# The rotation's exponential on both halves of the partitions, and two scatters per token tile over blank rows

### Which function is being tuned?

```python
# stage 1: a rotation per image in a 64-wide subspace
U, _ = qr(P)                                   # 288 x 64
v = silu(cond) @ W.T + b                       # 2016 angles per image
A[:, iu, ju], A[:, ju, iu] = v, -v             # skew, 64 x 64, one per image
R = expm(A)
z = x @ U
x = x + (z @ R - z) @ U.T
# stage 2: a transformer block with adaptive norms
mod = silu(cond) @ w_adaln + b_adaln           # shifts, scales and gates
h = modulate(layernorm(x)); x = x + g_msa * (attention(h, 16 heads) @ w_proj + b_proj)
xf = modulate(layernorm(x))
top-2 of 4 experts per token, softmax of the two logits -> cw
moe = sum_e cw[:, e] * (gelu(xf @ w1[e] + b1[e]) @ w2[e] + b2[e])
out = x + g_mlp * moe
```

### What was edited?

- The exponential's tiles become 128 partitions by 4 images by 64: images 0 to 3 lie on the lower 64 partitions, 4 to 7 on the upper. The products are as many as before, and alternate between the halves.
- The squarings begin at step 33, the first with both of its halves in that step, and still end with step 63. The second and third part of the polynomial's products move a step on.
- GpSimd rounds `w_qkv` and six of the late expert weight pieces after the first squaring's results, not right after the flags.
- ScalarE stores `slot_scratch` full of blank rows (token number 4096, all else zero) in 32 pieces of 512 rows, one in each step from 24 to 55.
- Each tile of 128 tokens is scattered twice, for its two experts, and not four times. The two places are made by a maximum and a sum over the masked ranks. The adding scatter skips numbers that are out of bounds.

```diff
+BLANK_AT = tuple(range(24, 56))
-SQ0 = 32
+SQ0 = 33
+NQ = NB // 2
+def halves_at(k):
+    if k == SQ0:
+        return ((0, 0), (0, 1))
+    return (((k - SQ0 + 1) // 2, (k - SQ0 + 1) % 2),) if SQ0 < k < SQ0 + 2 * NSQ - 1 else ()
...
-        Ab = sb("Ab", [D, NB, D], F32, a)
+        Ab = sb("Ab", [128, NQ, D], F32, a)
...
# SyncE
-            sp.dma_start(Ab[:], up_d.rearrange("b i j -> i b j")).then_inc(S["up_in"], 16)
+            for g in range(2):
+                sp.dma_start(Ab[g * D:(g + 1) * D], up_d[g * NQ:(g + 1) * NQ].rearrange("b i j -> i b j")).then_inc(S["up_in"], 16)
...
# GpSimd, constants
-            link(pool.iota(back[:], ...
-            link(pool.iota(base[:], ...
+            link(pool.memset(pay[:], 0.0))
+            link(pool.memset(pay[:, 0, PI:PI + 1].bitcast(I32), REG))
...
# GpSimd, before it rounds w_qkv
+            pool.wait_ge(S["sq_ready"], 2)
             pool.wait_ge(S["ld_wq"], 64)
             pool.tensor_copy(wqh[:, 0:2, :], wqr[:, 0:2, :]).then_inc(S["wq_split"], 1)
...
# GpSimd, scatter(i)
                 for t in range(NT):
-                    for e in range(NE):
-                        pool.indirect_dma_start(out=xs_d, out_offset=bass.IndirectOffsetOnAxis(ap=idx[:, t, e:e + 1], axis=0),
+                    for k in range(2):
+                        pool.indirect_dma_start(out=xs_d, out_offset=bass.IndirectOffsetOnAxis(ap=idx[:, t, k:k + 1], axis=0),
                                                 in_=pay[:, t, :], in_offset=None, bounds_check=NE * REG - 1)\
                             .then_inc(S["scat"], 16)
...
# ScalarE, side(k)
+                if k in BLANK_AT:
+                    n = BLANK_AT.index(k)
+                    if n == 0:
+                        act.wait_ge(S["const"], 2)
+                    act.dma_start(xs_d[n * T:(n + 1) * T, :].rearrange("(r p) c -> p r c", p=128),
+                                  bc(pay[:, 0:1, :], [128, NT, PW])).then_inc(S["blank"], 16)
...
# VectorE, one squaring
-                flag = bc(fsb[:, :, t:t + 1].bitcast(mybir.dt.int32), [D, NB, D])
+                flag = bc(fsb[:, :, t:t + 1].bitcast(mybir.dt.int32), [128, NQ, D])
                 for dst, src in ((RR, bank[2]), (RT, bank[3])):
-                    v.copy_predicated(dst[:], flag, view8(src)).then_inc(S["sq_ready"], 1)
+                    v.copy_predicated(dst[:], flag, view(src)).then_inc(S["sq_ready"], 1)
...
# VectorE, places(i)
-                v.tensor_tensor(idf[:], msk[:], back[:, i], ALU.mult).then_inc(S["masked"], 1)
-                v.tensor_tensor(idf[:], base[:, i], idf[:], ALU.subtract).then_inc(S["masked"], 1)
-                v.tensor_tensor(idx[:], ranks, idf[:], ALU.add).then_inc(S["idx"], 1)
+                for t in range(NT):
+                    v.scalar_tensor_tensor(idf[:, t, :], first[:], float(HALF), ranks[:, t, :], ALU.mult, ALU.add).then_inc(w, 1)
+                v.scalar_tensor_tensor(idf[:], idf[:], 1.0, msk[:], ALU.add, ALU.mult).then_inc(w, 1)
+                v.tensor_reduce(spot[:, 0, :], idf[:], AX.X, ALU.max).then_inc(w, 1)
+                v.tensor_reduce(spot[:, 1, :], idf[:], AX.X, ALU.add).then_inc(w, 1)
+                v.tensor_scalar(idx[:, :, 0], spot[:, 0, :], 1.0, None, ALU.subtract).then_inc(S["idx"], 1)
+                v.scalar_tensor_tensor(idx[:, :, 1], spot[:, 1, :], -1.0, spot[:, 0, :], ALU.add, ALU.subtract).then_inc(S["idx"], 1)
...
# TensorE
             def products(dst, lhsT, rhs, done):
-                for b in range(NB):
-                    last = mm(dst[0:D, b * D:(b + 1) * D], lhsT[:, b, :], rhs[:, b, :], start=True, stop=True)
+                for b in range(NQ):
+                    for g in range(2):
+                        p = slice(g * D, (g + 1) * D)
+                        last = mm(dst[p, b * D:(b + 1) * D], lhsT[p, b, :], rhs[p, b, :], start=True, stop=True)
                 last.then_inc(done, 1)
```

More of the change, by code:

```diff
@@ L64 @@
 LATE = (7, 8)
+MASKED = 13
+BLANK_AT = tuple(range(24, 56))
 PS_UPT, PS_RST, PS_FS, PS_A2, PS_A3, PS_A4, PS_H1, PS_H2, PS_RT = range(1, 10)
@@ L69 @@
 SKEW_DONE, ROWSUM_DONE, FLAGS_DONE, SCALED_DONE, B2_DONE, H1_DONE, R_DONE = range(1, 8)
-UP_DONE, DIAG_DONE = range(1, 3)
+UP_DONE, DIAG_DONE = 1, 3
 def vf_step(piece):
@@ L124, in build @@
         rank = sb("rank", [128, NT, NE])
-        back = sb("back", [128, NB, NT, NE])
-        base = sb("base", [128, NB, NT, NE])
         tid = sb("tid", [128, NB, NT], I32)
@@ L172, in build @@
         Cm = sb("Cm", [D, D], F32, a)
-        UT = sb("UT", [D, C], F32, a)
+        UT = sb("UT", [128, C], F32, a)
         sT = sb("sT", [CH + 1, NCH, NB], F32, a)
@@ L181, in build @@
         vf = sb("vf", [NB, D * D], F32, a)
-        bUs = sb("bUs", [D, D], F32, a)
-        Ab = sb("Ab", [D, NB, D], F32, a)
[L184 to L198, removed]
+        bUs = sb("bUs", [128, D], F32, a)
+        I2 = sb("I2", [128, D], F32, a)
+        Ab = sb("Ab", [128, NQ, D], F32, a)
+        A2 = sb("A2", [128, NQ, D], F32, a)
+        A3 = sb("A3", [128, NQ, D], F32, a)
+        A4 = sb("A4", [128, NQ, D], F32, a)
+        Bk = sb("Bk", [128, NQ, D], F32, a)
+        RR = sb("RR", [128, NQ, D], F32, a)
+        space = sb("space", [D, 1472], F32, a)
+        RT = sb("RT", [128, NQ, D], F32, a)
+        L = sb("L", [128, NQ, D], F32, a)
+        rs = sb("rs", [128, NQ], F32, a)
+        nrm = sb("nrm", [NQ, 2, 2], F32, a)
+        pw = sb("pw", [NQ, 2, NSQ], F32, a)
+        fs = sb("fs", [NQ, 2, NSQ + 1], F32, a)
+        fq = sb("fq", [NQ, 2, NSQ], F32, a)
+        dg = sb("dg", [NQ, 2, NQ, NSQ + 1], F32, a)
+        fsb = sb("fsb", [128, NQ, NSQ + 1], F32, a)
+        spare = sb("spare", [D, 2917], F32, a)
         Gs = sb("Gs", [D, NB, C], F32, a)
@@ L222, in build @@
         idf = sb("idf", [128, NT, NE], F32, ab)
-        idx = sb("idx", [128, NT, NE], I32, ab)
+        spot = sb("spot", [128, 2, NT], F32, ab)
+        idx = sb("idx", [128, NT, 2], I32, ab)
         QF = sb("QF", [128, 2, T], F32, ab)
@@ L293, in build @@
  gl_ps lgc top g_exp cw_ready
- masked rt_ps idx scat cnt_ps table
+ masked rt_ps idx scat blank cnt_ps table
  w_free w_hi w_lo m1_ps gelu ghi glo m2_ps eb_in eg sadd csel xt_ps xt_hi xt_lo apart""".split()
@@ L405, in wait_apart, with view @@
             engine.sem_inc(S["apart"], 1)
+        def view(b):
+            return b[:, 0:NQ * D].rearrange('p (b j) -> p b j', b=NQ)
         def vf_cols(n):
@@ L519, in load_pay @@
                 if not fixed(i, 0):
-                    wait_apart(sp, S["scat"], i * (NT * NE * 16))
+                    wait_apart(sp, S["scat"], i * (NT * 2 * 16))
                 for t in range(NT):
@@ L666, in _ @@
             load_weights(0, 0, first_expert, (0,))
-            sp.wait_ge(S["scat"], NB * NT * NE * 16)
+            sp.wait_ge(S["scat"], NB * NT * 2 * 16)
             first_row = slot_row(0)
@@ L717, in _ @@
             link(pool.memset(modt[:], 0.0))
+            link(pool.tensor_tensor(I2[:], ident[:, 0:D], ident[:, D:128], ALU.add))
             link(pool.tensor_scalar(halved[:], ident[0:D, 0:D], 0.5, None, ALU.mult))
@@ L769, in _ @@
                 split_unit(n, n)
-            pool.wait_ge(S["up_in"], 32)
-            pool.wait_ge(S["ld_bU"], 16)
-            pool.tensor_tensor(Ab[:], Ab[:], bc(bUs[:].unsqueeze(1), [D, NB, D]), ALU.add).then_inc(S["expm_pool"], 1)
+            pool.wait_ge(S["up_in"], 48)
+            pool.wait_ge(S["ld_bU"], 32)
+            pool.tensor_tensor(Ab[:], Ab[:], bc(bUs[:].unsqueeze(1), [128, NQ, D]), ALU.add).then_inc(S["expm_pool"], 1)
             pool.wait_ge(S["expm_dve"], FLAGS_DONE)
-            pool.tensor_tensor(dg[:], bc(ident[0:NB, 0:NB].unsqueeze(2), [NB, NB, NSQ + 1]),
-                               bc(fs[:].unsqueeze(1), [NB, NB, NSQ + 1]), ALU.mult).then_inc(S["expm_pool"], 1)
+            for g in range(2):
+                pool.tensor_tensor(dg[:, g], bc(ident[0:NQ, 0:NQ].unsqueeze(2), [NQ, NQ, NSQ + 1]),
+                                   bc(fs[:, g].unsqueeze(1), [NQ, NQ, NSQ + 1]), ALU.mult).then_inc(S["expm_pool"], 1)
+            pool.wait_ge(S["sq_ready"], 2)
             pool.wait_ge(S["ld_wq"], 64)
@@ L790, in _ @@
             pool.wait_ge(S["sq_ready"], 2 * NSQ)
-            pool.tensor_tensor(RT[:], RT[:], bc(ident[0:D, 0:D].unsqueeze(1), [D, NB, D]), ALU.subtract).then_inc(S["rotm"], 1)
+            pool.tensor_tensor(RT[:], RT[:], bc(I2[:].unsqueeze(1), [128, NQ, D]), ALU.subtract).then_inc(S["rotm"], 1)
+            pool.wait_ge(S["rotm"], 1)
             pool.wait_ge(S["vec_out"], 32)
[L794 to L797, removed]
             pool.memset(Ks[96:128], 1.0).then_inc(S["kones"], 1)
@@ L836, in scale_rows @@
                 pool.wait_ge(S["ld_scb"], i * 96 + 96)
-                if not fixed(i, 0):
-                    pool.wait_ge(S["scat"], i * (NT * NE * 16))
+                pool.wait_ge(*((S["blank"], NE * REG // T * 16) if fixed(i, 0) else (S["scat"], i * (NT * 2 * 16))))
```

(86 more changed lines are left out.)

34 lines of the change are left out of this document (15 added, 19 removed).

### What does the profiler show before the change?

One profiled execution on the slowest core, in us unless ns is written; L12 is line 12 of the kernel. 1 busy time (PEld: TensorE's weight loads), 2 busy tenths in 40 slices (PEclk: granted clock), 3 DMA queues, 4 the chain that ended last, 5 costly groups with the idle time before them and its releaser, 6 DMA issues. The chain is left out here.

```text
span 1725.6 us, 25992 instructions
## 1 busy us (share of the span) xinstructions
PE 1522.0 (88%) x8319; PEld 1007.7 (58%) x8319; DVE 971.5 (56%) x2450; ACT 761.2 (44%) x1435; POOL 527.2 (31%) x615
## 2 busy tenths in 40 slices
PE   7759986898989999899998998728999999999996
PEld 2348853334444354444544444327999999989986
DVE  4476634777787778778677765322334343333432
ACT  2111112376555566556565655203444444444443
POOL 2160022414232734535263414550313122131321
PEclk9999998799999899999999998658999999999998
DMA  5530003343433647445363623547877778687675
GB/s 133 148 118 3 1 8 108 114 139 105 125 101 104 228 113 250 117 162 189 103 224 106 223 84 135 182 176 303 290 238 257 260 232 290 214 286 247 237 252 169
DMA packets 156150, 292.23 MB, mean 169 GB/s; under 512 B 28037, under 2 KB 132997, under 8 KB 148742
## 3 DMA queue, kind: packets, MB, share of 16 engines
q1 hardware_dynamic: 135726, 238.15, 41.8%
q0 software_dynamic: 20320, 52.80, 10.2%
HBM read 195.61 MB, written 94.88 MB: 168 GB/s over the span
## 5 line engine op out<-in xcount | busy, mean ns | idle before, releaser
L1362 DVE TENSOR_REDUCE mx<-ringR 128x1 f32<-128x512 f32 x512 | 343.4, 683 | 85.9 <-PE ringR L1959 84.3
L1046 ACT ACTIVATE PT<-ringS 128x512 f32<-128x512 f32 x512 | 295.4, 596 | 186.0 <-PE ringS L1971 155.9
L1698 DVE TENSOR_TENSOR Gl<-GF,Gh 128x512 fp32r<-128x512 f32 (+1 forms) x171 | 110.7, 650 | 281.9 <-ACT Gh L1171 281.7
L906 POOL DMA_INDIRECT out_y<-et,xg x70 | 118.2, 1689 | 440.1 <-DVE et L1716 414.1
L1959 PE MATMUL ringR<-Ks,Qs 108*128 108x512 bf16 x512 | 209.4, 411 | 46.6 <-DVE mx L1362 32.2
L1907 PE MATMUL ringS<-xn,wt 128*128 128x512 f32 (+1 forms) x1026 | 249.2, 379 | 1.4 <-DVE xn L1689 1.4
L1166 ACT ACTIVATE GF<-ringS,b1s 128x512 f32<-128x512 f32 (+1 forms) x171 | 111.9, 655 | 291.1 <-PE ringS L1909 289.4
L1971 PE MATMUL ringS<-Qs,Ks 111*128 111x512 bf16 x512 | 202.4, 402 | 2.4 <-ACT PT L1046 2.4
L1907 PEld LDWEIGHTS ringS<-xn,wt 128*128 128x128 f32 x1026 | 180.6, 191 | 30.3 <-DVE xn L1689 1.8
L1959 PEld LDWEIGHTS ringR<-Ks,Qs 108*128 108x128 bf16 x512 | 55.1, 108 | 181.9 <-DVE mx L1362 113.2
L1985 PE MATMUL bankO<-PT,Va 128*32 128x512 f32 x1024 | 157.9, 664 | 1.6 <-issue 0.8
(11 more groups left out here) (396 smaller groups left out, 2704.3 us busy)
## 6 DMA issues: line engine op xcount, KB each, us to landing
wt<-split_scratch SPq DMA_DIRECT2D x57, 1824.0 KB, 11.8
split_scratch<-rec SPq DMA_DIRECT2D x36, 608.0 KB, 5.6
Qs<-qk_scratch SPq DMA_DIRECT2D x192, 72.0 KB
qk_scratch<-prt SPq DMA_DIRECT2D x96, 126.0 KB
xr<-slot_scratch SPq DMA_DIRECT2D x16, 704.0 KB, 5.6
xg<-slot_scratch SPq DMA_DIRECT2D x16, 592.0 KB, 4.0
Ks<-qk_scratch SPq DMA_DIRECT2D x32, 216.0 KB
raw<-in_w SPq DMA_DIRECT2D x36, 144.0 KB
```

Of the source, the lines that this page charges most:

```text
L906: pool.indirect_dma_start(out=out.rearrange("b t c -> (b t) c"), out_offset=bass.IndirectOffsetOnAxis(ap=xg[:, u, m, PI - XW:PI - XW + 1]. ...
L1046: act.activation(PT[:, h % 2, kt, :], shifted_bank(4 * h + kt), ACT.Exp, scale=SCALE)\
L1362: v.tensor_reduce(mx[:, q, s, t:t + 1], R[t % 2][:], AX.X, ALU.max, negate=True).then_inc(S["smax"], 1)
```

### How fast was the old version?

| | before |
|---|---|
| median of 3 executions | 1719.15 us (1716.35 to 1725.22) |
| profiled execution, its own time | 1727.58 us |
| span of its profile | 1725.6 us |
| PE / DVE / ACT / POOL busy | 88% / 56% / 44% / 31% |
| mean granted TensorE clock | 0.941 of full speed |
| DMA moved | 292.23 MB, mean 169 GB/s |
| HBM read / written | 195.61 MB / 94.88 MB |

### What happened to the run time?

The kernel now needs 0.78% less time.

| | before | after |
|---|---|---|
| median, 19 executions each | 1723.93 us (1716.35 to 1733.13) | 1708.69 us (1698.82 to 1717.61) |
| ratio to before, 95% interval | | 0.9922 [0.9907, 0.9937] |
| span of the profile | 1725.6 us | 1706.9 us |
| POOL busy | 527.2 us | 463.3 us |
| DMA moved | 292.23 MB | 312.89 MB |

The changed kernel is 0.78% faster, about 13 us by the ratio, 15 us by the medians and 18.7 us by the two profiled executions.

The account below looks back on a forecast made before the run. Bounds: the orthogonalisation's serial steps (first 230 us), the wait for the last scatters, and TensorE in the image loop between. Terms -8 -5 +2 -8.5 -1 +3, about -18 us, gave 1,701 us, range 1,684 to 1,722.

Parts of the forecast that it names:

- The exponential and the rounding: First 230 us: sixteen squarings 8 us less, the polynomial's operations 5 us less, rounding beside the squarings 2 us more.
- its own term of +2: Orthogonalisation stage: GpSimd's rounding, now beside the squarings, gives back 2 us.
- The stall on the blank stores: Steps 24 to 55: 42.5 MB of blanks need some 109 us; ScalarE stalls a little on a full queue, 3 us.
- The last scatters: End of image loop: eight fewer scatters make 10 us, less about 1.5 for longer index operations; -8.5 us.
- The scatters of the other images: Image loop: the other images' scatters are off the path, worth 1 us at most.
- The strongest way to the other side: Orthogonalisation: blank stores at 300 GB/s block ScalarE and pace every step, 30 us or more lost, 1,733 us; slower: 0.13.

### Why was the prediction right in the sum, and which terms were off?

The forecast was 1,701 us, 18 us below the time before, from six terms. The measured gain is 13 to 15 us. The main cause of the outcome: **the exponential on both halves wins 15 us in the first stage and the halved scatters win 9 us at the end of the image loop, but 32 blank stores, one per step, fill the DMA queue, block ScalarE's issues and give 12 us back.** With the exponential alone (four scatters per tile, no blank stores) the kernel took 1699.12 us (ratio 0.9871), with the scatters and blank stores alone 1721.48 us (1.0002), with all of it 1708.69 us (0.9922), and with all of it, the 32 stores spread over 40 steps, 1689.44 us (0.9836). That the sum came out near is in part luck: the exponential was forecast 4 us too small and the stall 9 us too small, and these two errors have opposite signs.

- **The exponential and the rounding: predicted -8, -5 and +2, together -11 us; measured -15.1** (end of the last orthogonalisation step, 227.06 us before and 211.94 us with the exponential alone). The mechanism was right: shorter operations in the step chain. The terms were too small. A copy takes 0.43 us and not 0.71, a scalar_tensor_tensor of the polynomial 0.42 and not 0.68 to 1.09. The sixteen matmuls of a product, which I counted as hardly faster, take 1.12 us and not 1.97. Steps outside the hold-ups take 2.72 us and not 3.05, which makes 10 us over the thirty steps of the squarings, where I had counted 8. Between step 24 and step 33 another 17.5 us were won: 6.2 because GpSimd's first rounding no longer holds up step 25, 7.7 in step 30, which lasted 12.3 us before, with most of the polynomial in it and the rounding beside it, and 4.6 after. Steps 34 to 63 took 2.8 us more than before in spite of the shorter operations, since the rounding holds them up by some 13 us now. What the rounding cost in its old place can't be told apart from the polynomial, so its own term of +2 is not checked.
- **The stall on the blank stores: predicted 3 us, measured 12.2.** This is the step that failed. I compared the blanks' total of 109 us with the length of steps 24 to 55 before the change, 113 us, and the rate was right: the DMA engines moved about 390 GB/s, one piece per 3.4 us. But I had just forecast shorter steps, and did not put those into the comparison: without blanks and with the new exponential the same steps took 101 us (89.2 to 190.2 us). And I left out the 5.1 MB of SyncE's own loads and stores in the same stretch, 13 us more at 390 GB/s. The two make some 122 us of transfers for 101 us of steps; the pieces that the queue holds at the end take up a part of the difference, and ScalarE stands still for the rest. With the old exponential and its steps of 3.05 us the same stores cost 5.2 us, with the new one 12.2 (224.16 against 211.94 us), with the stores in four of five steps 1.4 (213.33), and with eight pieces of 32 nothing (211.57).
- **The last scatters: predicted -8.5 us, measured -8.1.** From the first scatter of the last image to the first expert matmul it took 35.8 us before and 26.8 after, 9.0 less, and the longer index operations took 0.9 us more (from the last sum over the masks to the last index 1.4 us before, 2.3 after), where I had feared 1.5. The size was right, by two errors that cancel. Eight scatters of 1.28 us fewer make 10.2. I had not seen that the second scatter was held 3.8 us before and would not be after, nor that the first slot's weights would now fall on the last scatters and delay the row load from 4.4 to 9.2 us after the last one's start. With the weights asked for after the rows that delay was 4.0 us.
- **The scatters of the other images: predicted -1 us, nothing can be shown.** The stretch from the first to the last score maximum was 763.3 us before and 759.6 after, but 757.8 to 768.3 over the eight profiles, and both ends of that range come from kernels whose image loops are the same, with two scatters per tile.
- **The strongest way to the other side** was a pace set by the blank stores, at 300 GB/s and 30 us or more. The mechanism was the real one; the rate was 390 GB/s and the loss 12 us.

Whether the new place of GpSimd's rounding is worth anything once the blanks set the pace isn't shown. With the rounding right after the flags the kernel took 1714.28 us (ratio 0.9949), 4.6 us more than the changed kernel, give or take 5. The step that it holds up lasts 10 us in either place.

What stays open: the parts don't add up to the microsecond. -22 us for the exponential alone, 12 for the stall and -9 for the scatters would make -19, the ratio gives -13 (-16 to -11). The interval of the exponential alone is 7 us wide to each side, which covers this, and no run separates it further.

### What carries over to other kernels?

In these runs a bulk transfer that is issued from an engine in a serial chain cost next to nothing only while its pieces were asked for no faster than the queue drained: divide bytes per piece by the measured rate (here 1.33 MB by 390 GB/s, 3.4 us), and compare with the step time **after** the change. Count what other queues move in the same stretch, here 5.1 MB beside 42.5. If a change both adds such transfers and shortens the steps that are to hide them, recompute the second with the first. And where two parts of a change can be run apart, do it: here one half alone was faster than the whole, and the repair was one line that spread the same bytes over more steps.

### What did the runs show of the hardware that I had not expected?

- A blocked DMA issue holds everything behind it in ScalarE's queue: 0.38 us with room in the queue, 3.35 us at the steady pace, 6.59 us at the longest. DMA engines that were busy all the time did not otherwise slow TensorE, ScalarE and VectorE: with the stores spread out, at 382 GB/s between 175 and 212 us, most steps took 2.7 us as they do without any blanks.
- A VectorE operation on a single element per partition, 0.22 us otherwise, was stretched to 3.61 us beside a GpSimd subtraction of 3.82 us. The same subtraction stretched one to 3.87 us before.
- Between step 63 and the first score maximum the kernels took 54.8 to 61.5 us. The two shortest, 54.8 with eight blank pieces and 55.5 with the spread ones, are also the ones in which the matmuls of U with the first image took 939 ns in the mean. They took 1,070 ns before, after the change, with the exponential alone and with the weights asked for after the rows, where the stretch is 59.4 to 61.5 us; the two kernels that are left lie between (1,065 ns and 58.8 us, 1,044 ns and 57.2 us). The granted clock over 215 to 255 us doesn't explain it, for it goes the other way: it is 1.00 (2.4 GHz) in the four slowest, 0.95 and 0.89 in the two between and 0.83 in the two shortest. With eight blank pieces it was still 1.00 up to 233 us and fell in the 3 us after it, in which TensorE had nothing to do. I can't say from these runs what made the difference.
